# Score products for the row maxima in pairs of 64 array rows, and a last stage in 128 partitions

## What was changed

Tiles t and t+7 (heads 0, 2, ... lie in the first half of the new row order, heads 1, 3, ... in the second) form six pairs; a pair's two products use rows 0 to 63 and rows 64 to 127 of TensorE, each into its own bank, and report once, behind the second. Tile 6 has heads of both kinds and stays a full-height product. A batch has 21 uses of the ring in place of 39. `AHEAD` and `MAXES` are given in uses; `FIRST` places K of batch 1 and V of batch 0 between the maxima of batch 0. The row order changes from pairs of neighbouring heads to even heads, then odd heads, so `scores` reads its queries with a stride. In the last stage `x` after attention goes to HBM during the loop (`keep_x`), comes back in 128 partitions during the expert tiles, and the results are read by two engines' queues in four parts.

```diff
+WHOLE = (ROWS // 2) // 128
+PAIRS = [(t, t + WHOLE + 1) for t in range(WHOLE)]
+USERS = [(tiles, c) for tiles in PAIRS[:3] + [(WHOLE,)] + PAIRS[3:] for c in range(len(CH))]
+SM = len(USERS)
...
-AHEAD = 13
-MAXES = [(1, 1, 1), (2, 1, 1), (1, 2, 0), (0, 2, 1), (0, 3, 0), (2, 1, 1),
-         (2, 1, 1), (0, 2, 1), (0, 3, 0), (0, 3, 1), (0, 2, 0), (0, 1, 2)]
+AHEAD = 7
+MAXES = [(1, 1, 0), (0, 1, 1), (1, 0, 0), (1, 0, 1), (1, 1, 0), (1, 1, 0),
+         (0, 1, 1), (0, 1, 0), (1, 1, 0), (1, 0, 1), (1, 0, 0), (1, 0, 1)]
...
-FIRST = [("k", 0, 0), ("k", 0, 1), ("x", 0, 0), ("q", 0, 0)] + [("s", 0, n) for n in range(SM)] + [("m", 0, 0)] \
-    + [("k", 1, 0), ("k", 1, 1)] + [("s", 1, n) for n in range(4)] + [("v", 0, 0), ("v", 0, 1)] \
-    + [("s", 1, n) for n in range(4, AHEAD)]
+ASIDE = {10: ("k", 1, 0), 12: ("k", 1, 1), 14: ("v", 0, 0), 16: ("v", 0, 1)}
+FIRST = [("k", 0, 0), ("k", 0, 1), ("x", 0, 0), ("q", 0, 0)] \
+    + [use for n in range(SM) for use in [("s", 0, n)] + ([ASIDE[n]] if n in ASIDE else [])] \
+    + [("m", 0, 0)] + [("s", 1, n) for n in range(AHEAD)]
...
     for use in order:
-        n = 2 if use[0] in "kv" else 1
-        mine = sorted((at + x) % 3 for x in range(n))
+        pair = use[0] == "s" and len(USERS[use[2]][0]) == 2
+        n = 2 if pair or use[0] in "kv" else 1
+        mine = [(at + x) % 3 for x in range(n)]
+        if not pair:
+            mine.sort()
...
             def take_max(b, n):
-                t, c = n // NC, n % NC
-                r = score_rows(t)
+                tiles_, c = USERS[n]
                 dve.wait_ge(sm_made, b * SM + n + 1)
...
-                dve.tensor_reduce(maxes[0:r, b % 2, t, c:c + 1], ps[0:r, BANKS["s", b, n][0], 0:CH[c]], AX.X,
-                                  ALU.max).then_inc(sm_taken, 1)
+                for t, bank in zip(tiles_, BANKS["s", b, n]):
+                    r = score_rows(t)
+                    dve.tensor_reduce(maxes[0:r, b % 2, t, c:c + 1], ps[0:r, bank, 0:CH[c]], AX.X,
+                                      ALU.max).then_inc(sm_taken, 1)
...
             def make_scores(b, n):
...
-                rows = q_block[:, b % 2, :, :].rearrange("p h n -> p (h n)")[:, t * 128:t * 128 + r]
-                pe.matmul(ps[0:r, BANKS["s", b, n][0], 0:CH[c]], rows, k_hi[:, b % 2, CO[c]:CO[c] + CH[c]],
-                          start=True, stop=True).then_inc(sm_made, 1)
+                block = q_block[:, b % 2, :, :].rearrange("p h n -> p (h n)")
+                for u, (t, bank) in enumerate(zip(tiles_, BANKS["s", b, n])):
+                    r = score_rows(t)
+                    of = slice(64 * u, 64 * u + 64) if len(tiles_) == 2 else slice(0, 128)
+                    mm = pe.matmul(ps[0:r, bank, 0:CH[c]], block[of, t * 128:t * 128 + r],
+                                   k_hi[of, b % 2, CO[c]:CO[c] + CH[c]], start=True, stop=True)
+                mm.then_inc(sm_made, 1)
...
+                queries = q_stack[0:KROWS, i % 2, 0:ROWS].rearrange("p (u h n) -> p u h n", u=2, h=NP)
...
-                                   q_stack[0:KROWS, i % 2, hp * PW:(hp + 1) * PW], start=True, stop=True)
+                                   queries[:, :, hp, :], start=True, stop=True)
...
+            def keep_x(c):
+                sp.wait_ge(y_added, (c + 1) * CB)
+                sp.dma_start(x_d[c * CT:(c + 1) * CT].rearrange("(b q) d -> q b d", b=CB),
+                             xs[0:NQ, c * CB * D:(c + 1) * CB * D].rearrange("q (b d) -> q b d", b=CB)) \
+                    .then_inc(x_out, DMA)
...
+            for p in range(len(PARTS)):
+                sp.dma_start(in_rows(y_in[0], p), by_part(y_d[0:TOK], p)).then_inc(y_back[p], DMA)
+            sp.wait_ge(x_back, len(PARTS) * DMA)
+            for p in range(len(PARTS)):
+                sp.wait_ge(added, 2 * p + 2)
+                sp.dma_start(by_part(out.rearrange("b q d -> (b q) d"), p), in_rows(xs, p)).then_inc(out_done, DMA)
...
+            for p in range(len(PARTS)):
+                act.dma_start(in_rows(y_in[1], p), by_part(y_d[TOK:2 * TOK], p)).then_inc(y_back[p], DMA)
```

More of the change, by code:

```diff
@@ L53 @@
 NC = len(CH)
-SM = RT * NC
+WHOLE = (ROWS // 2) // 128
+PAIRS = [(t, t + WHOLE + 1) for t in range(WHOLE)]
+USERS = [(tiles, c) for tiles in PAIRS[:3] + [(WHOLE,)] + PAIRS[3:] for c in range(len(CH))]
+SM = len(USERS)
+TAKEN = [0]
+for _tiles, _c in USERS:
+    TAKEN.append(TAKEN[-1] + len(_tiles))
 UNITS = 2 * KT
@@ L67 @@
 NCH = B // CB
+TP = B * NQ // 128
+PARTS = [(0, 8), (8, 15), (15, 21), (21, 25)]
 FT = [(0, 128), (128, 128), (256, 96)]
@@ L189, in lay_out @@
     for use in order:
-        n = 2 if use[0] in "kv" else 1
-        mine = sorted((at + x) % 3 for x in range(n))
+        pair = use[0] == "s" and len(USERS[use[2]][0]) == 2
[3 more added lines that the diff above has]
+            mine.sort()
         at += n
         banks[use] = [4 + x for x in mine]
-        before[use] = sorted({held[x] for x in mine if held[x] is not None}, key=order.index)
-        for x in mine:
-            held[x] = use
+        before[use] = sorted({held[x] for x in mine if held[x] is not None},
+                             key=lambda other: (order.index(other[:3]), other[3]))
+        for k, x in enumerate(mine):
+            held[x] = (*use, k if pair else 0)
     return banks, before
@@ L233, in sem @@
             return stack.enter_context(nc.semaphore(name))
-        xs = sb("xs", [NQ, B * D])
+        xs = sb("xs", [128, B * D])
         q_part = sb("q_part", [128, 3, B * NQ], BF16)
@@ L267, in build @@
         hmask = sb("hmask", [128, H], BF16)
+        mask = sb("mask", [128, H], BF16)
         rnk = sb("rnk", [NQ, E])
@@ L308, in build, with by_part, part_of, in_rows @@
         zeros = k_flat[:, w_end:w_end + (E + SPARE) * ROW].rearrange("p (t r) -> p t r", r=ROW)
-        y_in = [k_flat[0:NQ, n * B * D:(n + 1) * B * D] for n in (0, 1)]
+        x_d = nc.dram_tensor("after_attention", [TOK, D], F32).ap()
+        y_in = [k_flat[:, n * TP * D:(n + 1) * TP * D] for n in (0, 1)]
+        def by_part(rows, p):
+            a, z = PARTS[p]
+            return rows.rearrange("(q t) d -> q t d", q=128)[:, a:z, :]
+        def part_of(tile, p):
+            a, z = PARTS[p]
+            return tile[:, a * D:z * D]
+        def in_rows(tile, p):
+            return part_of(tile, p).rearrange("q (t d) -> q t d", d=D)
         def const(name, rows=128):
@@ L337, in build @@
         mask_in = sem("mask_in")
+        mask_ready = sem("mask_ready")
         zeroed = sem("zeroed")
@@ L415, in build @@
         t_y_out = [sem(f"t_y_out{n}") for n in range(SLOTS)]
-        y_back = [sem(f"y_back{n}") for n in range(NCH)]
+        x_out = sem("x_out")
+        x_back = sem("x_back")
+        y_back = [sem(f"y_back{n}") for n in range(len(PARTS))]
         added = sem("added")
@@ L420, in build, with freed @@
         block = stack.enter_context(nc.Block())
-        def freed(eng, kind, b, n):
+        def freed(eng, kind, b, n, half):
             if kind == "s":
-                eng.wait_ge(sm_taken, b * SM + n + 1)
+                eng.wait_ge(sm_taken, b * TAKEN[SM] + TAKEN[n] + half + 1)
             elif kind == "x":
@@ L482, in load_x @@
             def load_x(first, last, done):
-                sp.dma_start(xs[:, first * D:last * D].rearrange("q (b d) -> q b d", d=D),
+                sp.dma_start(xs[0:NQ, first * D:last * D].rearrange("q (b d) -> q b d", d=D),
                              x[first:last].rearrange("b q d -> q b d")).then_inc(done, DMA)
@@ L511, in stacks @@
                         r = (2 * s + u) * HD
-                        dst = q_stack[r:r + HD, par, 0:ROWS].rearrange("p (h n) -> p h n", h=NP)
-                        sp.dma_start(dst[:, :, u * NQ:(u + 1) * NQ],
+                        dst = q_stack[r:r + HD, par, u * HW:(u + 1) * HW].rearrange("p (h n) -> p h n", h=NP)
+                        sp.dma_start(dst,
                                      q_part[64 * u:64 * u + 64, part, b * NQ:(b + 1) * NQ]).then_inc(q_in[par], DMA)
@@ L533, in _ @@
                 max_rows(i + 1)
+                if i % CB == 0 and i >= CB:
+                    keep_x(i // CB - 1)
             sp.wait_ge(st_made, (B - 1) * UNITS)
@@ L539, in _ @@
                 sp.dma_start(w2[0:fr, :, t, :], w2_t[:, f0:f0 + fr, :].rearrange("e f d -> f e d")).then_inc(w_in, DMA)
+            keep_x(NCH - 1)
             sp.wait_ge(zeros_ready, 2)
@@ L557, in load_tile, with load_part @@
                 sp.dma_start(t_row[:, slot, :], rows_d[bass.ds(row, 128), :]).then_inc(t_row_in[slot], DMA)
-            tiles(load_tile)
+            def load_part(s, turn, slot):
+                load_tile(s, turn, slot)
+                if s % 12 == 8 and s < 12 * len(PARTS):
+                    sp.wait_ge(x_out, NCH * DMA)
+                    sp.dma_start(in_rows(xs, s // 12), by_part(x_d, s // 12)).then_inc(x_back, DMA)
+            tiles(load_part)
             for slot in range(SLOTS):
```

(41 more changed lines are left out.)

## What the kernel has to compute

```python
def xattn(x, z, Wq, Wkv, Wo):
    Q = (x @ Wq.T).reshape(B, xN, 16, 8)
    KV = (z @ Wkv.T).reshape(B, zN, 2, 16, 8)
    K, V = KV[:, :, 0], KV[:, :, 1]
    attn = softmax(einsum('bqhd,bkhd->bhqk', Q, K) * 8 ** -0.5, axis=-1)
    return einsum('bhqk,bkhd->bqhd', attn, V).reshape(B, xN, 128) @ Wo.T

def ffn(h, wqkv, w1, w2):            # E = 8 experts, F = 352
    q, k, v = split(h @ wqkv.T, 3, axis=-1)
    logits = einsum('bsej,bsj->bse', softmax(q[..., :, None] * k[..., None, :]), v)
    top, idx = top_k(logits, 2); scores = softmax(top)
    # each token: sum over its two experts of scores * ((silu(a) * g) @ w2[e].T), a, g = split(h @ w1[e].T)

x = x + tanh(g_xattn) * xattn(layernorm(x), ctx, Wq, Wkv, Wo)
x = x + tanh(g_ffn) * ffn(layernorm(x), wqkv, w1, w2)
```

## Where the time went without the edit

| | us |
|---|---|
| time, median of 3 runs | 1381.6 |
| profiled execution, its own time | 1376.86 |
| its span in the trace | 1375.1 |
| TensorE matmul busy | 1241.9 (90%) |
| VectorE busy | 987.7 (72%) |
| ScalarE busy | 855.7 (62%) |
| GpSimd busy | 558.9 (41%) |
| reductions to maxima, VectorE (L981), 1248 of 649 ns | 752.5 |
| products for the maxima, TensorE (L1342), 1248 of 381 ns | 413.0 |
| exact scores, TensorE (L1441), 3072 of 250 ns | 359.1 |
| products with V, TensorE (L1455), 6144 of 340 ns | 344.3 |

### Its profile

One profiled execution on the slowest core, in us unless ns is written; L12 is line 12 of the kernel. 1 busy time (PEld: TensorE's weight loads), 2 busy tenths in 40 slices (PEclk: granted clock), 3 DMA queues, 4 the chain that ended last, 5 costly groups with the idle time before them and its releaser, 6 DMA issues.

```text
span 1375.1 us, 33660 instructions
## 1 busy us (share of the span) xinstructions
PE 1241.9 (90%) x12768; PEld 742.6 (54%) x12768; DVE 987.7 (72%) x2295; ACT 855.7 (62%) x1453; POOL 558.9 (41%) x560
## 2 busy tenths in 40 slices
PE   5899899999999999999999999999999999389990
PEld 1255555555555555555555555555555556267880
DVE  5687777777778777877787787878787875534443
ACT  1267666766766676767776676667677767245550
POOL 6325433432643354335433543364336420424440
PEclk9999999999999999999999999999999999789995
DMA  5766556666666666665666566656666755312215
GB/s 105 94 77 82 71 65 76 82 81 82 94 82 82 82 92 83 80 77 82 88 78 82 77 90 78 82 77 90 77 85 86 96 69 120 91 50 59 59 54 151
DMA packets 95149, 113.74 MB, mean 83 GB/s; under 512 B 38240, under 2 KB 64480, under 8 KB 94862
## 3 DMA queue, kind: packets, MB, share of 16 engines
q1 hardware_dynamic: 89070, 104.03, 54.7%
q0 software_dynamic: 4896, 7.09, 2.4%
q10 hardware_dynamic: 1024, 0.46, 0.1%
HBM read 25.57 MB, written 9.77 MB: 26 GB/s over the span
## 4 chain that ended last, share of the span: by engine, by line
PE 70%; DVE 17%; issue 5%; ACT 3%; DMA 2%; SPq 1%; POOL 1%; ACTq 0%; POOLq 0%; DVEq 0%
PE ps L1455 18%; PE ps L1342 16%; PE ps L1441 16%; DVE maxes L981 12%; PE ps L1507 5%; PE ps L1331 4%; PE ps L1320 4%; PE ps L1518 3%; PE ps L1527 1%; SPq L564 1%; ACT probs L795 1%; DVE stats L966 1%; DVE xs L1022 1%; PE ps L1363 1%; PE ps L1376 0%
## 5 line engine op out<-in xcount | busy, mean ns | idle before, releaser
L981 DVE TENSOR_REDUCE maxes<-ps 128x1 f32<-128x482 f32 (+3 forms) x1248 | 752.5, 649 | 204.9 <-PE ps L1342 199.2
L795 ACT ACTIVATE probs<-ps 128x800 f32<-128x800 f32 (+1 forms) x768 | 616.5, 839 | 211.0 <-PE ps L1441 206.7
L1342 PE MATMUL ps<-k_hi,q_block 128*128 128x482 bf16 (+3 forms) x1248 | 413.0, 381 | 38.3 <-DVE maxes L981 15.7
L1441 PE MATMUL ps<-q_stack,k_stack 98*128 98x200 bf16 (+1 forms) x3072 | 359.1, 250 | 4.5 <-issue 3.4
L1455 PE MATMUL ps<-probs,v_ones 128*32 128x200 f32 x6144 | 344.3, 340 | 4.0 <-issue 3.9
L1441 PEld LDWEIGHTS ps<-q_stack,k_stack 98*128 98x128 bf16 (+1 forms) x3072 | 269.1, 101 | 99.0 <-issue 47.0
L626 POOL TENSOR_TENSOR k_mid<-k_full,k_hi 128x361 bf16<-128x361 f32 x128 | 112.4, 878 | 421.8 <-ACT k_hi L721 421.8
L1455 PEld LDWEIGHTS ps<-probs,v_ones 128*32 128x32 f32 x6144 | 160.7, 109 | 149.9 <-issue 76.6
L1342 PEld LDWEIGHTS ps<-k_hi,q_block 128*128 128x128 bf16 (+1 forms) x1248 | 110.0, 98 | 203.7 <-DVE maxes L981 95.9
L631 POOL TENSOR_TENSOR k_lo<-k_rest,k_mid 128x361 bf16<-128x361 f32 x128 | 112.8, 881 | 10.0
L628 POOL TENSOR_TENSOR k_rest<-k_full,k_hi 128x361 f32<-128x361 f32 x128 | 112.7, 880 | 0.0
(11 more groups left out here) (140 smaller groups left out, 796.4 us busy)
## 6 DMA issues: line engine op xcount, KB each, us to landing
k_stack<-k_hi SPq DMA_DIRECT2D x96, 361.0 KB, 8.7
k_stack<-k_mid SPq DMA_DIRECT2D x64, 361.0 KB, 14.8
ctx<-in_ctx_t SPq DMA_DIRECT2D x64, 180.5 KB, 3.5
k_stack<-k_lo SPq DMA_DIRECT2D x32, 361.0 KB, 17.7
q_stack<-q_part SPq DMA_DIRECT2D x384, 12.5 KB
v_ones<-sorted_rows SPq DMA_DIRECT2D x57, 65.0 KB
k_stack<-expert_out SPq DMA_DIRECT2D x16, 200.0 KB
k_stack<-in_w_t SPq DMA_DIRECT2D x1, 2816.0 KB, 9.3
```

The costliest lines, as they stand in the source:

```text
L795: act.activation(probs[0:r, u % 4, :].rearrange("p (a n) -> p a n", a=2), ps[0:r, 2 * (u % 2):2 * (u % 2) + 2, 0:CT], ACT.Exp).then_inc(ex ...
L981: dve.tensor_reduce(maxes[0:r, b % 2, t, c:c + 1], ps[0:r, BANKS["s", b, n][0], 0:CH[c]], AX.X, ALU.max).then_inc(sm_taken, 1)
L1342: pe.matmul(ps[0:r, BANKS["s", b, n][0], 0:CH[c]], rows, k_hi[:, b % 2, CO[c]:CO[c] + CH[c]], start=True, stop=True).then_inc(sm_made, 1)
L1441: mm = pe.matmul(ps[0:r, 2 * (u % 2) + n // 2, (n % 2) * PW:(n % 2 + 1) * PW], k_stack[0:KROWS, i % 2, hp, at_:at_ + r], q_stack[0:KROWS, ...
```

## Expected

It took TensorE's in-order stream to set the pace, VectorE some way below. From 1381.6 us it took 70 (loop), 8 (end) and 3 (K and V at the start), about 1300; predicted 1302 us, range 1268 to 1350.

## Measured

New time over old: 1.137, so slower.

The changed kernel takes 1576.87 us (median; 1559.02 to 1588.72) beside 1382.15 us of the kernel before: 1.137 times as long, 95% interval 1.127 to 1.147. It was forecast at 1302 us.

A forecast was written before the change was run, and what follows sets the result against it.

The forecast's parts named there:

- the halves overlap, and a batch loses 18 x 0.20 = 3.6 us of TensorE's stream: Batch loop: if the 18 half-height pairs overlap fully, TensorE's stream loses 3.6 us a batch, 115 us in all.
- 60% of that remains, about 70 us: Batch loop: VectorE at 88% busy and three banks, two per pair, leave about 70 us of the 115 us gain.
- The named way to the other side: Batch loop: halves don't overlap, TensorE stands for VectorE about 1 us a batch; about 1402 us, slower given 0.08.
- The last stage: End of kernel: fewer columns in 128 partitions, larger pieces and two issuing engines make it an estimated 8 us shorter.
- The start: First maxima: placing K and V between them saves about 3 us.

## Looking back

### Why the prediction was wrong

Main cause: a pair waited for both of its banks before its first product, and reported once behind its second, so in the ring of three PSUM banks TensorE's in-order stream stood still until VectorE had reduced the first half of the pair before, or ScalarE had copied K or V out. With the products made full-height again, in the same order of instructions and the same banks, waiting and reporting by one bank took 1426.5 us and by two at once 1596.4 us: 170 us, beside a loss of 195 us of the changed kernel. With half-height pairs themselves this was not run.

- **Forecast: the halves overlap, and a batch loses 18 x 0.20 = 3.6 us of TensorE's stream.** The overlap came in 15 pairs of 18: there the second half began 6 ns after the first (median). In the three with tile 12, which has 64 query rows in place of 128, it began 0.30 us after, so they don't overlap. The steps between two products for the maxima fell from 3.66 to 1.13 us a batch. The stream became 2.5 us shorter there, and longer by more next to it.
- **Forecast: 60% of that remains, about 70 us, since a pair takes two of three banks. This step failed.** The banks were counted as a discount on a gain, for a VectorE that would be 88% busy, and not as a wait of their own. VectorE was busy for 287 of 420 us, 68%, and waited too. In the plan of the change many pairs stand four exact scores apart. From the first product to its reduction's start it is about 0.42 us, the reduction takes 0.65 us, the release 0.15 us: the next pair can't start before some 1.2 us, and TensorE has only about 0.3 + 4 x 0.086 us of work between. The steps from an exact score to such a product rose from 1.48 to 7.83 us a batch, 6.35 us. In steps that VectorE's reductions ended lie 3.8 us of the 7.83. With reductions cut from 652 to 277 ns (fewer columns read) the median step shrank by the same 0.38 us, and the kernel took 1431.6 us.
- **The named way to the other side, about 1 us a batch and 1402 us**, had this very wait, TensorE standing for VectorE when a pair must hold two of three banks, but tied it to halves that don't overlap, and gave slower a chance of 0.08. The wait came with halves that do, several times as large.
- **Not priced: K and V, which take two banks as well.** A product behind them formerly took the third bank; a pair must wait for ScalarE's copy. From K to a pair it is 1.43 us for 0.40 us, and in the 7.83 us behind exact scores there are 1.7 us that end with ScalarE's copies of K and V. With the pairs spread out the kernel took 1568.8 us, not clear of the 1576.9 us given the spread of either: the steps behind exact scores fell to 3.38 us a batch, and those behind K and V rose from 1.53 to 4.76 us.
- **Not priced: the change of height.** With single banks throughout, in the places of the products before, half height took 1413.1 us and full height 1375.3 us. A step from an exact score to a half-height product takes 0.181 us for 0.086 us, the step back 0.306 us for 0.213 us; the two kinds of steps grew by 1.24 and 0.89 us a batch (2.64 - 1.40 and 3.86 - 2.97), more than the 1.33 us that the overlap gave there (3.81 - 2.48). These places part 8 of the 18 pairs, so the overlap could give more where all stand together. That the change costs, and not half height by itself, fits the steps behind V, whose products use 64 rows too: there the half-height product came after 0.105 us and the full-height one after 0.204 us. The Trainium skill, TensorEngine Tiling (Array Packing), Key Properties, says that a change of tiling mode drains TensorE; the trace agrees in so far as about 0.09 us is lost at each change.
- **Not priced: the granted clock.** The loop spent 198 us at the lower of the two levels, 3 us before. It isn't the main cause: the full-height kernel with two banks at once has 41 us of it and is slower still. But it has a large share. Of batches 3 to 27, nine of the changed kernel ran wholly at the full clock and took 39.6 us each, the same nine before 35.2 us. So of the 6.7 us by which the mean batch grew (42.16 - 35.50), some 2.2 us, 70 us over 32 batches, go with the clock: an estimate, as no run holds the clock alone. The four executions fit it: between mean clocks of 0.948 and 0.925, some 76 us more at the lower level by these figures and the spans, lie 29.7 us (1559.0 to 1588.7). The steps from an exact score to a pair are as long at the full clock, 7.9 us a batch.
- **The ends.** The last stage, forecast 8 us shorter, became 11.5 us shorter from its first read to the end (26.8 to 15.3 us). The start, forecast 3 us shorter, became 8.5 us longer with pairs; with single full-height products it was 1.4 us shorter. Without the pairs the rest of the change takes 1375.3 us for 1382.

In sum, from medians, each step on top of the one before: the rest of the change with full-height single products -7 us, these moved into the places of the pairs +51, two banks at once +170, half height with its overlap, changes and clock -19 (1596.4 to 1576.9): 1577 us. The last step nets more than one thing. On the nine batches at the full clock half height takes 39.6 us and full height 41.6 us, and the lower clock, by the estimate above, takes most of that gain back. Part of the price of a change of height falls into the wait: from an exact score to a pair it is 0.642 us at half height and 0.746 us at full (medians).

### What to carry to other kernels

When two results share one use of a bank ring, work out the cycle before the gain: product, report, reduction of the bank that comes free last, release. If the in-order engine has less work than that between two uses, it stands, however fast the products are. Wait and report by single bank even where the instructions come in pairs (worth 170 us here with full-height products, not tried with half-height ones), keep other two-bank users away from them, and count each change between full-height and half-height products as a step with a price of its own. The Trainium skill, TensorEngine Tiling (Array Packing), Gotcha 1: PSUM Pressure, says that different row tiles can't use one PSUM bank at the same time; no run here shows it, since each half had a bank of its own.

### What was not expected of the hardware

Two half-height products, in rows 0 to 63 and 64 to 127, started 6 ns apart and ran as long as one, where both had 128 query rows. Where the second had 64 (three pairs a batch) it started 0.30 us behind the first; at full height it was 0.30 us there too, for 0.20 us. Each change between heights cost about 0.09 us on TensorE.

The granted clock was lower with half-height pairs, though TensorE was marked busy for about as long: in the middle of the loop for 363 of 420 us at a mean clock of 0.93, and with full-height products, two banks a use, for 354 of 420 us at 1.00. Busy time is itself longer at the lower clock. One fall of the changed kernel, in its view of stretches:

```profile
634.00:644.50 10.50, 8.44 (x87) 4.50 (x79) 7.41 (x18) 7.24 (x11) 4.82 (x6) 1.00 1.05 114
644.50:651.00 6.50, 6.16 (x46) 2.65 (x46) 3.85 (x7) 2.51 (x4) 5.36 (x7) 0.50 0.73 76
```

Ahead of the fall TensorE was busy for 8.44 of 10.5 us, with three pairs ahead of which it stood, for 0.52, 0.96 and 0.40 us, until banks were free. At 0.50, the 1.2 GHz level, sixteen products with V took 1.56 us, at the full clock 0.89 us. What exactly the fall hangs on stays open; no run was made for it.
